# Attention kernel on eight cores: score, projection and context work ordered in groups of four units instead of two, with eight probability buffers

**Profiler page.** One profiled execution on the slowest core, in us unless ns is written; L12 is line 12 of the kernel. 1 busy time (PEld: TensorE's weight loads), 2 busy tenths in 40 slices (PEclk: granted clock), 3 DMA queues, 4 the chain that ended last, 5 costly groups with the idle time before them and its releaser, 6 DMA issues.

```text
span 593.2 us, 9337 instructions; the slowest of 8 cores (590.8 to 593.2 us)
## 1 busy us (share of the span) xinstructions
PE 557.0 (94%) x3559; PEld 375.0 (63%) x3559; DVE 458.6 (77%) x546; ACT 311.4 (52%) x382; POOL 71.4 (12%) x58
## 2 busy tenths in 40 slices
PE   4898989999999999999999999999999988999992
PEld 1666547666566566566566566666545878888871
DVE  5867687789999889998988999888889385334444
ACT  2575444666555656655666565655599323443320
POOL 2420001001001000100100000000000133434411
PEclk9998999999999999999999999999999698999997
DMA  8851254312313132330322121030080207000002
GB/s 229 266 156 60 15 149 73 109 54 72 54 56 108 4 90 54 73 92 23 102 23 70 50 25 38 0 107 1 5 281 0 72 22 263 2 0 2 0 1 75
DMA packets 35789, 42.67 MB, mean 72 GB/s; under 512 B 17347, under 2 KB 17347, under 8 KB 35738
## 3 DMA queue, kind: packets, MB, share of 16 engines
q1 hardware_dynamic: 35738, 42.01, 25.7%
HBM read 40.72 MB, written 1.11 MB: 71 GB/s over the span
## 4 chain that ended last, share of the span: by engine, by line
PE 85%; DVE 6%; ACT 4%; issue 3%; DMA 0%; ACTq 0%; POOLq 0%; POOL 0%; SPq 0%; DVEq 0%
PE f_w_ps L2253 28%; PE f_acc_ps L2319 17%; PE f_s_ps L2307 15%; PE f_acc_ps L2429 8%; PE f_acc_ps L2439 3%; PE f_w_ps L2235 3%; PE f_s_ps L2439 3%; ACT f_prob L1806 2%; PE f_s_ps L2338 2%; PE f_w_ps L2226 1%; PE f_w_ps L2307 1%; PE f_acc_ps L2274 1%; DVE f_stats L1867 1%; ACT f_v L1721 1%; PE f_acc_ps L2368 1%
## 5 line engine op out<-in xcount | busy, mean ns | idle before, releaser
L1806 ACT ACTIVATE f_prob<-f_s_ps,f_top,f_x_scale 128x1024 f32<-128x1024 f32 x121 | 146.2, 1208 | 123.4 <-PE f_s_ps L2307 103.4
L2253 PE MATMUL f_w_ps<-f_wkv,f_zt 64*128 64x512 f32 x768 | 182.1, 391 | 0.0
L2253 PE MATMUL f_w_ps<-f_zt,f_wkv 64*128 64x512 f32 x720 | 176.4, 391 | 0.0
L1981 DVE TENSOR_TENSOR f_prob<-f_prob,f_edge 128x1024 f32<-128x1024 f32 x120 | 146.7, 1223 | 36.1 <-ACT f_prob L1806 35.4
L2000 DVE TENSOR_TENSOR f_sums<-f_sums,f_prob 128x1024 f32<-128x1024 f32 x120 | 147.0, 1225 | 5.3 <-ACT f_prob L1806 0.7
L2253 PEld LDWEIGHTS f_w_ps<-f_wkv,f_zt 64*128 64x128 f32 x768 | 137.8, 186 | 10.3
L2253 PEld LDWEIGHTS f_w_ps<-f_zt,f_wkv 64*128 64x128 f32 x720 | 133.4, 186 | 16.2 <-DVE f_kst L1958 0.3
L2319 PE MATMUL f_acc_ps<-f_prob,f_v 128*64 128x512 f32 x512 | 125.7, 612 | 0.0
L2307 PE MATMUL f_s_ps<-f_q,f_kst 64*128 64x512 f32 x726 | 111.4, 408 | 6.8 <-ACT f_prob L1806 6.8
L2307 PEld LDWEIGHTS f_s_ps<-f_q,f_kst 64*128 64x128 f32 x726 | 65.6, 184 | 66.1 <-ACT f_prob L1806 29.8
L2319 PEld LDWEIGHTS f_acc_ps<-f_prob,f_v 128*64 128x64 f32 x512 | 31.3, 137 | 59.6 <-issue 54.6
(11 more groups left out here) (137 smaller groups left out, 473.9 us busy)
## 6 DMA issues: line engine op xcount, KB each, us to landing
f_xt<-in_xt SPq DMA_DIRECT2D x32, 256.0 KB, 3.8
f_adj<-in_adj_t SPq DMA_DIRECT2D x16, 512.0 KB, 4.0
f_w_raw<-in_w SPq DMA_DIRECT2D x4, 2048.0 KB, 13.6
f_z<-in_x SPq DMA_DIRECT2D x28, 256.0 KB, 2.6
f_ht<-in_h_target SPq DMA_DIRECT2D x4, 256.0 KB, 4.5
f_sums<-in_Wq SPq DMA_DIRECT2D x2, 512.0 KB, 7.3
f_v<-in_x SPq DMA_DIRECT2D x1, 1024.0 KB, 11.2
f_sums<-in_Wk SPq DMA_DIRECT2D x2, 512.0 KB, 15.1
```

The lines of the kernel that those rows point to most:

```text
L1806: act.activation(prob[:, u % PR], score_banks(u)[:], ACT.Exp, bias=top[:, 3, m:m + 1], scale=scale).then_inc(exp_ok, 2)
L1981: dve.tensor_tensor(prob[:, u % PR], prob[:, u % PR], edge[:, p % 2, j].unsqueeze(1).broadcast_to([P, 2, T]), ALU.mult).then_inc(prob_ok, 1)
L2253: last = pe.matmul(task_bank(task), x, y, start=((part, k, i) == (0, 0, 0)), stop=False)
```

**Starting point.**

| | us |
|---|---|
| median of 3 runs | 594.75 |
| the profiled execution's own time | 595.3 |
| its span in the trace (slowest core, 6) | 593.2 |
| TensorE busy, whole span | 557.0 (94%) |
| VectorE busy, whole span | 458.6 (77%) |
| ScalarE busy, whole span | 311.4 (52%) |
| TensorE busy from 250 to 300 us, inside periods 1 to 6 | 49.39 of 50 |
| VectorE busy from 250 to 300 us | 45.97 of 50 |
| ScalarE busy from 250 to 300 us | 29.46 of 50 |

**Reference program.**

```python
# D = 512, H = 8 heads, HD = 64, S = T = 4096
hs = layer_norm(h_source, ln1); ht = layer_norm(h_target, ln1)
q = (ht @ Wq + bq) / sqrt(HD);  k = hs @ Wk + bk;  v = hs @ Wv + bv     # 8 heads
logits = where(edge_mask, einsum('thd,shd->hts', q, k), -1e30)
ctx = einsum('hts,shd->thd', softmax(logits), v)
ht = layer_norm(ht + ctx @ Wo + bo, ln2)
out = layernorm(x + ht + gelu(ht @ W1) @ W2)
```

**Modification.** In periods 1 to 6 the order on TensorE becomes, for every four units: scores, a third of the projection pair (8 of 24 matmul pairs), scores, a third, scores, a third with the two closing rank products, scores, then the context products of the four units of the group before. The swap of row halves, and its wait, falls inside the second third. The probability buffers become eight; the four new ones lie where `tq` was. ScalarE takes K after the exponent of a group's third unit and V after its fourth, with a wait for the V buffer's last reader; two small ScalarE steps move by one unit.

```diff
+RING = 8
+GROUP = 4
+    def prob_at(u):
+        at = u % RING
+        return mem["prob"][:, at] if at < PR else mem["prob_late"][:, at - PR]
+    def grouped(u):
+        return UNITS <= u < UNITS * LAST
     def done_tasks(u):
+        if grouped(u):
+            both = fill[u - u % QT][0]
+            return {2: list(both[:1]), 3: list(both[1:])}.get(u % QT, [])
...
-        return [(p + 2, (2, 6, 8, 10).index(at))] if p + 2 < NC and at in (2, 6, 8, 10) else []
+        return [(p + 2, (2, 6, 7, 10).index(at))] if p + 2 < NC and at in (2, 6, 7, 10) else []
...
-        return [1] if u == 7 else [p + 1] if 0 < p < NC - 1 and at == 0 else []
+        return [1] if u == 7 else [p + 1] if 0 < p < NC - 1 and at == 1 else []
...
+                if c > 1:
+                    act.wait_ge(pv_ok, UNITS * (c - 2) + UNITS - QT + q + 1)
                 act.activation(v_sb[:, c % 2, q], result, ACT.Copy, scale=x_rstd[:, c % 3, q:q + 1]).then_inc(act_took, 1)
...
-            if u >= PR:
-                act.wait_ge(pv_ok, u - PR + 1)
-                act.wait_ge(added, add_at[u - PR])
+            if u >= RING:
+                act.wait_ge(pv_ok, u - RING + 1)
+                act.wait_ge(added, add_at[u - RING])
...
+        def project_third(both, third):
+            if third == 0:
+                for task in both:
+                    free_bank(task)
+                    wait_operands(task)
+            for n in range(8 * third, 8 * third + 8):
+                part, k, i = n // (3 * KT), n % (3 * KT) // 3, n % 3
+                if n == 3 * KT:
+                    pe.wait_ge(halves, place[both[-1]] + 1 - first_both + (both[0] != ("V", 0, 0)))
+                both_products(both, part, k, i)
+            if third == 2:
+                for task in reversed(both):
+                    rank_product(task)
...
+        done = 0
         for u in range(0, len(units), 2):
+            if grouped(u):
+                if u % GROUP == 0:
+                    for v in range(u, u + GROUP):
+                        scores(v)
+                        if v < u + GROUP - 1:
+                            project_third(fill[u][0], v - u)
+                    for v in range(done, u):
+                        products(v)
+                    done = u
+                continue
             scores(u)
...
-            for v in (u - 2, u - 1):
-                if v >= 0:
-                    products(v)
+            for v in range(done, u):
+                products(v)
+            done = u
```

More of the change, by code:

```diff
@@ L1208, in fast_regions @@
     in_turn([("kst", [P, PAIRS, 2, CH], F32R), ("v", [P, 2, QT, D])], [("w12", [P, WR, 2, 2 * D], F32R)])
-    in_turn([("q", [P, 2, PAIRS, T], F32R), ("tq", [P, 2, KT, T], F32R)], [("hg", [P, 2, H, T], F32R)])
+    with ExitStack() as stack:
+        sb("q", [P, 2, PAIRS, T], F32R, stack=stack)
+        sb("tq", [P, 2, KT, T], F32R, stack=stack)
+    in_turn([("below_late", [P, 2, PAIRS, T]), ("prob_late", [P, RING - PR, 2, T])], [("hg", [P, 2, H, T], F32R)])
     sb("xt", [P, KT, CH])
@@ L1805, in scalar @@
             act.wait_ge(scores_ok, 2 * u + 2)
-            act.activation(prob[:, u % PR], score_banks(u)[:], ACT.Exp, bias=top[:, 3, m:m + 1], scale=scale).then_inc(exp_ok, 2)
+            act.activation(prob_at(u), score_banks(u)[:], ACT.Exp, bias=top[:, 3, m:m + 1], scale=scale).then_inc(exp_ok, 2)
             if u == UNITS * LAST:
@@ L1980, in mask @@
             dve.wait_ge(exp_ok, 2 * u + 2)
-            dve.tensor_tensor(prob[:, u % PR], prob[:, u % PR], edge[:, p % 2, j].unsqueeze(1).broadcast_to([P, 2, T]),
+            dve.tensor_tensor(prob_at(u), prob_at(u), edge[:, p % 2, j].unsqueeze(1).broadcast_to([P, 2, T]),
                               ALU.mult).then_inc(prob_ok, 1)
@@ L1995, in add_probs @@
                 dve.wait_ge(rank_sum_ok, 1)
-                first = prob[:, (u - 1) % PR]
+                first = prob_at(u - 1)
             else:
@@ L1999, in add_probs @@
                 first = sums[:, m]
-            dve.tensor_tensor(sums[:, m], first, prob[:, u % PR], ALU.add).then_inc(added, 1)
+            dve.tensor_tensor(sums[:, m], first, prob_at(u), ALU.add).then_inc(added, 1)
         def inverse_den(task):
@@ L2239, in project, with both_products @@
                 rank_product(task)
+        def both_products(both, part, k, i):
+            a, b = ((0, 0), (1, 0), (0, 1))[i]
+            for n, task in enumerate(both):
+                x, y = product(task, (UPPER, LOWER)[(n + part) % 2], k, a, b)
+                last = pe.matmul(task_bank(task), x, y, start=((part, k, i) == (0, 0, 0)), stop=False)
+                if (k, i) == (KT - 1, 2) and (part == 0 or task == ("V", 0, 0)):
+                    last.then_inc(halves, 1)
+        def project_third(both, third):
[11 more added lines that the diff above has]
+                    rank_product(task)
         def project_both(both, part):
@@ L2249, in project_both @@
             for k in range(KT):
[L2250 to L2255, removed]
+                for i in range(3):
+                    both_products(both, part, k, i)
             if part == 1:
@@ L2318, in products @@
                 rows = slice(h * HD, (h + 1) * HD)
-                last = pe.matmul(acc_ps[rows, m], v_sb[:, p % 2, j, m * P + h * HD:m * P + (h + 1) * HD], prob[:, u % PR, h],
+                last = pe.matmul(acc_ps[rows, m], v_sb[:, p % 2, j, m * P + h * HD:m * P + (h + 1) * HD], prob_at(u)[:, h],
                                  start=((p, j) == (0, 0)), stop=((p, j) == (LAST, QT - 1)))
```

**Effect.** About level: a run takes 0.31% less time than it did.

| | before | after |
|---|---|---|
| median of 7 runs each, us | 594.75 | 593.0 |
| lowest to highest, us | 593.96 to 595.25 | 591.35 to 593.53 |
| the profiled execution's own time, us | 595.3 | 593.53 |
| its span, us | 593.2 (core 6) | 591.6 (core 5) |
| VectorE busy from 250 to 300 us, inside periods 1 to 6, of 50 us | 45.97 (core 6) | 46.36 (core 5) |

The ratio after to before is 0.9969, 95% interval 0.9957 to 0.9981: about 1.8 us faster, within 1.1 to 2.6 us.

What follows compares the result with a forecast made beforehand. The prediction took TensorE's spacing of matmul starts as the bound. Its terms, -8.9 for the round, +8 for the swap, -3.1 for exponent waits and +1.5 for new waits, were summed to about -2 us: 592.8 us, range 588.5 to 598.5.

Steps and rivals of the forecast that it cites:

- TensorE sets the end: Where the change acts, TensorE matmuls run nearly without a gap, VectorE has about a tenth free; only matmul start spacing counts.
- One round of context products saved: One of two rounds between scores and context products per four units goes: about 0.37 us a group, 8.9 us over 24.
- The swap inside a third: Row halves now swap inside a projection third, exposing drain, semaphore and weight load: 0.33 us a group, 8 us over 24.
- the reordering itself: TensorE's new order over 24 groups: the saved round, -8.9 us, against the added swap, +8 us.
- Waits for the exponent: Scores' waits for the exponent, 3.1 us, should mostly go: a group's last exponent can hide behind four context products.
- 1.5 us come back: Allowance of 1.5 us for a group's second scores waiting for the exponent and for K tiles VectorE takes late.
- The sum: All terms together, -8.9 + 8 - 3.1 + 1.5, given as about -2 us, with 592.8 us predicted.

**Why the prediction came out right, and which of its terms did not.**

The main cause of the measured 1.8 us is a wait for the exponent that the kernel before had once in each of periods 1 to 5. There ScalarE made a tile of x, took K and took V ahead of one exponent; the next scores waited, and that group lasted about 13.3 us instead of 12.6. Five times 0.69 (13.31 - 12.62) is 3.45 us. With that x step alone moved behind the exponent, in the old order with four buffers, the kernel took 591.6 us instead of 594.9. Against this gain the new order lost 1.9 us in three groups of period 1, where VectorE took the K tile late and TensorE waited for its bank.

Point by point:

- *TensorE sets the end; only the spacing of its starts counts.* Shown for 21 of the 24 groups: without the swap's gap and its wait these shortened by 0.39 us each and the time fell by 8.0 us, although VectorE was busy for 47.6 of 50 us there. The three groups with the late K tile kept their length; there VectorE sets it.
- *One round of context products saved is 0.37 us a group, 8.9 us in all.* The rows after give 0.24 us from scores and 0.18 from products, 0.42; with a second round put back into the new order the groups took 13.01 us instead of 12.58, 0.43 more. The mechanism was right, the size 0.06 us too small. The Trainium skill, page "TensorEngine Tiling (Array Packing)", section Key Properties, says that a change of tiling mode drains TensorE. The trace fits that: scores and projections run as 64*128, context products as 128*64, and time is lost at those borders (0.80 us for scores behind products, 0.68 between projections); no run here separates a drain from other causes at the same border.
- *The swap inside a third costs 0.33 us a group, 8 us in all.* The second third lasts 2.19 us against 1.82, and without swap and wait an ordinary group is 0.39 us shorter. Right mechanism, again 0.06 us too small. Its parts (last matmuls, semaphore, weight load) were not measured one by one.
- *So the reordering itself gains 0.9 us*, 0.04 us a group. It does: ordinary groups took 12.62 us before, on the mean of the eight cores, and 12.58 after. That the net came out right although both prices were too small is luck: both were off by the same 0.06 us.
- *Waits for the exponent worth 3.1 us go.* They went, and each was worth 0.69 us rather than its 0.61 of visible idle time, 3.45 us in all. The reason given, that the last exponent of a group now has four products to hide behind, fits the rows after: this exponent ended at 180.08 us, and the next scores started at 181.83, without a wait. What had made it late, the x step with K and V ahead of it, the prediction did not see; moving that step by one unit was enough in the old order.
- *1.5 us come back as waits of the second scores and as K tiles that VectorE takes late.* This term missed. The second scores never waited in periods 1 to 6. The K tiles alone cost more than the whole allowance: three groups took 12.87, 13.35 and 13.46 us, 1.94 us too long together. With the four additions of the output bias moved out of period 1 they took 12.87, 12.76 and 12.58, and the kernel 591.8 us.
- *The sum.* The prediction's own terms, -8.9 + 8 - 3.1 + 1.5, make -2.5 us and not "about -2"; they lead to about 592.3 us and not to the 592.8 that it states.

The measured terms are -0.9 for the ordinary groups, -3.45 for the waits and +1.94 for the late K tiles: -2.4 us. This is what the stretch from the first scores of period 1 to the third scores of period 7 lost on the traces of the eight cores (313.3 to 310.9 us). The medians of the whole kernel fell by 1.8 us, and the interval of 1.1 to 2.6 holds the 2.4; the time ahead of the stretch and behind it differs from core to core by 1 and 3 us. So the mechanism was right but for the waits of the second scores, and that the stated 592.8 us lies 0.2 us from the measured 593.0 is luck.

**What to carry to other kernels.**

Before reordering a busy engine's whole stream, look for groups of the stream that are longer than their neighbours: five groups longer by about 0.7 us were worth 3.45 us here, nearly four times what the new order saved in all the others (0.9 us), and one helper step moved by one unit won them. When a reordering takes away one loss, check whether it puts another in: here a wait on the engine's own earlier matmuls (0.39 us) was nearly as dear as the round of context products that was saved (0.43 us). VectorE, busy for 46.4 of 50 us, was late where its extra work bunched: four additions moved to a period with slack made two groups 1.5 us shorter together.

**What the runs showed that had not been expected.**

Scores between two stretches of projections cost 0.68 us, as much as three further projection pairs at 0.23: changing operands and PSUM banks within one tiling cost nothing that shows. In the old order, with scores between the two halves, the swap cost nothing that shows either: the new order with a second round put back took 13.01 us a group, and without the 0.39 us of the exposed swap that is 12.62, the mean of the old order (an estimate from these runs). A wait that shows as 0.61 us of idle time lengthened its group by about 0.7. Ordinary groups of the old order came in two lengths, 12.58 and 12.63 us, those of the new order in one, 12.58; why was not isolated. The lateness of VectorE settled by itself: after three long groups the stream ran for 20 groups at 12.58 us without a further wait.
